# Moving one input load of a fused attention and expert block from the ScalarE queue to third place on the SyncE queue

**Profiler page.** How to read it: one execution, slowest core, us unless ns; L and a number is a source line. 1 busy time by engine, 2 the same in 40 slices (tenths; PEclk the granted TensorE clock), 3 DMA queues, 4 the chain that set the end, 5 groups by cost and what they waited for, 6 DMA issues and landing times.

```text
span 41.4 us, 920 instructions; the slowest of 8 cores (36.9 to 41.4 us)
## 1 busy us (share of the span) xinstructions
PE 33.5 (81%) x347; PEld 23.9 (58%) x347; DVE 19.2 (46%) x69; ACT 15.6 (38%) x43; POOL 10.9 (26%) x32
## 2 busy tenths in 40 slices
PE   0799207999995998939999999999999899899300
PEld 0241007999632653606258638888999678789100
DVE  1100002641006399379937005619678989746300
ACT  0860001230760663030693059402069999103000
POOL 3994003899400007100000000000583020430600
PEclk9999999999999999999999999999999999999999
DMA  0269999841000000000000000000000000000211
GB/s 0 12 133 219 278 201 274 275 177 48 0 0 0 0 0 0 0 0 0 0 0 16 0 0 0 0 16 0 0 0 0 8 0 0 0 0 0 63 32 32
DMA packets 1011, 1.84 MB, mean 45 GB/s; under 512 B 112, under 2 KB 624, under 8 KB 1008
## 3 DMA queue, kind: packets, MB, share of 16 engines
q1 hardware_dynamic: 864, 1.47, 13.4%
q10 hardware_dynamic: 144, 0.33, 3.1%
HBM read 1.67 MB, written 0.13 MB: 44 GB/s over the span
## 4 chain that ended last, share of the span: by engine, by line
PE 53%; DMA 14%; ACT 12%; issue 8%; DVE 3%; POOL 3%; POOLq 1%
DMA xq_sb<-xq_w 14%; PE ps L534 10%; PE ps L526 5%; PE ps L482 5%; PE ps L519 4%; PE ps L492 4%; ACT act L399 4%; ACT relu L393 3%; PE ps L573 2%; PE ps L467 2%; PE ps L463 2%; PE ps L472 2%; PE ps L464 2%; PE ps L564 2%; PE ps L455 2%
## 5 line engine op out<-in xcount | busy, mean ns | idle before, releaser
L374 ACT ACTIVATE probsT<-ps 128x512 f32<-128x512 f32 x8 | 4.1, 602 | 3.9 <-PE ps L526 3.9
L301 POOL TENSOR_TENSOR rstd<-var_eps,power 128x1 f32<-128x1 f32 x2 | 1.1, 572 | 12.8 <-DVE var_eps L754 12.8
L713 DVE TENSOR_REDUCE q_sb<-ps 128x3 f32<-128x384 f32 x8 | 3.9, 548 | 0.7 <-PE ps L496 0.7
L449 PE MATMUL ps<-warm 128*128 128x512 bf16 x7 | 3.2, 630 | 1.2 <-DVE warm L834 1.2
L737 DVE RECIPROCAL inv_den<-ps 128x128 f32<-128x128 f32 x2 | 1.9, 958 | 4.0 <-PE ps L534 4.0
L534 PE MATMUL ps<-probsT,keys 128*32 128x128 f32 x64 | 3.3, 275 | 0.1
L685 DVE BATCH_NORM_STATS2 stat<-ps 128x6 f32<-128x128 f32 x2 | 0.5, 298 | 5.8 <-PE ps L455 5.8
L482 PE MATMUL ps<-mask_add,ident 128*128 128x512 bf16 x8 | 3.0, 484 | 0.1
L573 PE MATMUL ps<-ncT,ffn_sb 128*128 128x128 f32 x24 | 3.1, 278 | 0.0
L534 PE MATMUL ps<-probsT,ones 128*32 128x128 f32 x64 | 2.9, 276 | 0.0
L573 PEld LDWEIGHTS ps<-ncT,ffn_sb 128*128 128x128 f32 x24 | 2.8, 192 | 0.0
(11 more groups left out here) (112 smaller groups left out, 70.2 us busy)
## 6 DMA issues: line engine op xcount, KB each, us to landing
ffn_sb<-ffn_w SPq DMA_DIRECT2D x1, 576.0 KB, 7.9
down_sb<-down_w SPq DMA_DIRECT2D x1, 384.0 KB, 8.3
cv_sb<-cv_w ACTq DMA_DIRECT2D x1, 320.0 KB, 5.8
xq_sb<-xq_w SPq DMA_DIRECT2D x1, 224.0 KB, 5.6
mask_in<-masks SPq DMA_DIRECT2D x1, 128.0 KB, 5.8
out<-x SPq DMA_DIRECT2D x2, 64.0 KB, 1.6
```

The costliest lines, as they stand in the source:

```text
L374: act_e.activation(probsT[:, j, g, :, :].rearrange("p i q -> p (i q)"), bank(j, g), ACT.Exp).then_inc(s_probs, 1)
L449: pe.matmul(bank(1, 3), warm[:, 0:P], warm[:, :], start=True, stop=True)
L713: dve.tensor_reduce(q_sb[:, j, 0, first:first + (PACKED - 1) * HEAD_ROWS + 1:HEAD_ROWS], bank(j, g, 0, PACKED * P).rearrange("p (i k) -> p ...
```

**Old kernel.**

| | before |
|---|---|
| time, median of 3 | 43.44 us (43.28 to 43.57) |
| time of the profiled execution | 43.42 us |
| its span, slowest core (core 7) | 41.4 us |
| spans of cores 0 to 7 | 39.3, 40.6, 39.7, 40.1, 40.2, 36.9, 36.9, 41.4 us |
| PE busy, core 7 | 33.5 us (81%) |
| DVE, ACT, POOL busy | 19.2, 15.6, 10.9 us |
| largest step in the chain of work that ended last | the load of `xq`, 14% |

**Task.**

```python
x = x + jnp.tanh(g_xattn[0]) * attention(value=ctx, key=ctx, query=layernorm(x), mask, Wv, bv, Wk, bk, Wq, bq, Wo, bo)
x = x + jnp.tanh(g_ffn[0]) * experts(layernorm(x), gate_weight, gate_bias, up, down, shared_up, shared_down)
...
v, k, q = value @ Wv.T + bv, key @ Wk.T + bk, query @ Wq.T + bq     # 16 heads of 8
scores = jnp.where(mask == 0, -1e9, einsum('bhqd,bhkd->bhqk', q, v) / sqrt(8))
out = einsum('bhqk,bhkd->bhqd', softmax(scores), k)   # then @ Wo.T + bo
...
# experts: sigmoid router in 2 groups, best 2 of 8 experts, relu(h)^2 of inner size 64 each,
# plus a shared expert of inner size 256
```

**Modification.** The load of `cv` is issued by SP, third, behind `xq` and the masks and ahead of `ffn`, in place of ACT. What waits for it is unchanged.

```diff
         def _(sp):
             sp.dma_start(xq_sb[:, :], xq_w[:, :]).then_inc(s_xq, 16)
             sp.dma_start(mask_in[:, :, :], masks[:, :, :]).then_inc(s_masks, 16)
+            sp.dma_start(cv_sb[:, :], cv_w[:, :]).then_inc(s_cv, 16)
             sp.dma_start(ffn_sb[:, :], ffn_w[:, :]).then_inc(s_ffn, 16)
             sp.dma_start(down_sb[:, :], down_w[:, :]).then_inc(s_down, 16)
...
-
-            act_e.dma_start(cv_sb[:, :], cv_w[:, :]).then_inc(s_cv, 16)
 
             act_e.wait_ge(s_warm, 1)
             act_e.activation(table[:, :], warm[:, 0:1], ACT.Exp).then_inc(s_table, 1)
```

**Forecast.** The prediction took the kernel's start as bound by its loads; xq's gain mostly spent on cv, summing to 0.15 us gained to 0.4 us lost on the late cores, so no change: 43.4 us, between 42.8 and 44.0 us.

**After the run.** Change in run time: +1.6%.

| | before | after |
|---|---|---|
| time, median of 6 each | 43.50 us (43.13 to 44.12) | 44.22 us (43.85 to 44.68) |
| ratio to the kernel before | | 1.0155 (95% interval 1.0079 to 1.0231) |
| time of the profiled execution, its slowest core's span | 43.42, 41.4 us | 43.85, 42.0 us |
| PE, DVE, ACT, POOL busy, slowest core | 33.5, 19.2, 15.6, 10.9 us | 33.8, 19.2, 15.6, 10.9 us |

The account below looks back on a forecast made before the run.

Parts of the forecast that it names:

- The step that failed: Load of cv: behind 672 KB it lands at 7.0 us in core 7, 0.4 us later, 0.15 us ahead of first use.
- the choice of cores: Sum worked out on late cores 7 and 3: between 0.15 us gained and 0.4 us lost.
- Its 0.70 us of PE work: PE's work on xq at the start: 0.70 us moves ahead of the wait for cv, xq landing about 1 us earlier.
- The issue by ScalarE that went away: ACT's issue of the cv load: its 0.40 us goes away but is on no path that sets the end.
- The counter-case: Start of projections: slow cores begin up to 0.4 us earlier, longer at faster matmul rate, 42.8 us; over 1% faster: 0.27.

**Why the prediction was wrong.**

The forecast was 43.4 us, no change, between 42.8 and 44.0 us. The measured time is 44.22 us against 43.50 us, ratio 1.0155.

**The main cause.** Issuing cv (the context with the value and key weights) third instead of on a queue of its own moves its issue from 0.79 to 1.69 us, and it then crosses the engines while they move little: 127 and 138 GB/s on the mean of the cores from 4 to 5 and from 5 to 6 us, where they moved 248 and 233 before. It lands at 7.2 us in the median core where it landed at 5.8 us, and PE's first use of it comes 1.1 us later on the mean of the cores. Everything from the scaled queries to the end takes the same 28.6 us in every core of both kernels, or a tenth more, so the span grows by 1.2 us on the mean; it grows by 0.6 us in the slowest core. With cv second instead of third on the same queue, issued at 1.22 us, it landed at 5.0 us and the kernel took 0.951 of its time before, about half of that gain, by the traces, through a faster matmul rate. Still second but issued at 1.67 us, it landed at 6.6 us (0.983 by medians). Third behind a small transfer on the other queue, but issued at 1.23 us, it landed at 5.4 us (0.940). So most of the delay goes with the time of the issue. (These runs were made apart from the traces of the change; the two last named were made side by side, and there 0.45 us of issue time made 1.3 us of landing.) The last 0.6 us to the 7.2 us of the changed kernel may be what the masks ahead of it add, close to the 0.4 to 0.5 us that their 128 KB take at 250 to 300 GB/s; that is an estimate, and no run shows it alone.

**The step that failed** is the one on cv's landing: that with 672 KB in front it lands where the masks landed before, at 7.0 us in core 7, 0.15 us ahead of its first use. It landed at 7.6 us there. The step took one rate for all bytes. After the change the engines of that core moved 133 and 62 GB/s from 4 to 6 us, where the same stretch had 239 and 249 before, so the bytes ahead didn't set the landing. Two runs made side by side show the same: with a transfer of only 8 KB ahead of cv, which moves its issue to 1.70 us, cv landed at 7.0 us; with 128 KB more in the transfer ahead, and the issue left at 1.22 us, at 5.9 us. In core 3, the other late core, the same step said 7.7 us and missed the other way: cv landed at 6.3 us, and that core's span shrank from 40.1 to 38.1 us.

**A second error lay in the choice of cores.** The loss was worked out for the two late cores, 7 and 3. In cores 0, 2, 5 and 6 cv had landed at 4.7 to 5.2 us; after the change it landed there at 6.7 to 7.6 us. Before, two cores spanned only 36.9 us; after, seven of eight span 40.3 to 42.0 us, and any of them can be the slowest: in the six executions after the change it was core 7, 3, 4, 4, 1 and 2.

**What was right.** xq (x with the query weights), alone on the engines, lands sooner, as forecast, and by more: at 3.8 instead of 6.4 us in core 7, where 1 us was expected. Its 0.70 us of PE work did move ahead of the wait for cv, which is why 1.0 us of later landing in core 7 cost only 0.44 us of later first use. The issue by ScalarE that went away was on no path.

**The counter-case**, 42.8 us through a faster matmul rate or a sooner cv, didn't come about: PE's idle time only moved from ahead of xq to ahead of cv (2.07 and 2.35 us in core 7), and from the first use of cv to the scaled queries the cores needed 4.6 us on the mean before and 4.7 after. With five matmuls that nothing reads put in the idle time, the same stretch took 3.2 us and the kernel 0.985 of its time before, though cv landed as late; so the rate is worth 1.5 us, but not what the change cost.

**The rival that fell** is the loss of the second queue. With cv on ScalarE's queue but issued at 1.67 us, as late as after the change, it landed at 9.5 us and the kernel took 1.110 of its time before.

**What stays open** is what makes the rate fall. With ffn (576 KB, issued behind cv) held back until cv had landed, cv landed at 6.1 us instead of 7.2, but the mean rate from 4 to 5 us was 133 GB/s, as low as the 127 after the change. The fall has no fixed place in time either: with 128 KB more in the transfer ahead of cv it came a microsecond later (255 GB/s from 4 to 5 us, 114 from 5 to 6) than with cv second and nothing added (155 and 197). The Trainium skill, page "DMA: Bandwidth & Descriptors", section "Latency and other measured facts", puts an access to the chip's memory at 0.2 us on average and 2 us at high load. Packets of up to 2.0 us after the change fit the second figure, but one of 3.4 us in the run with the small transfer ahead of cv doesn't; no run here varied the load of the other cores, so this wasn't shown.

**What to carry to other kernels.**

When the first loads of all cores start together, order and time of issue can decide more than bytes: put the load that starts the long chain out within the first issues, and what is needed later (here the masks) behind it. A landing can't be had by dividing bytes by one rate; look at the GB/s of each microsecond and at single packets, and ask which load will cross a stretch of low rate. Judge a change to the loads on all cores, because the cores with slack are the ones that lose it. And check the clock column against the time of matmuls of one shape, as it can read 1.00 where no record stands.

**What the runs showed of the hardware that was not expected.**

- An issue later by 0.45 us moved a landing by 1.6 us (5.0 to 6.6 us, median core), with the same queue, order and bytes; against a run made beside it, which had 8 KB more ahead on the other queue, by 1.3 us.
- Single packets of 2,560 bytes, 102 ns each when unhindered, took up to 1,959 ns after the change, while the mean rate of the eight cores halved from 4 to 6 us (127 and 138 GB/s, after 258 from 3 to 4 us). Before the change no microsecond from 3 to 8 us had less than 217 GB/s.
- Two loads issued together on two queues landed nearly together, with 128 packets per core each: xq (224 KB) and cv (320 KB) at 6.4 and 6.6 us, cv (320 KB) and ffn (576 KB) at 9.6 and 9.7 us, in core 7. The gap was at most 0.3 us in 15 of 16 cases, 0.8 us in core 4 before the change. A queue of its own made the smaller one wait for the larger.
- TensorE, idle for 2.45 us in core 5, dropped to the half clock soon after (granted clock 0.71 from 7 to 8 us, 0.50 after) and ran the projections at it; with the idle time filled by five matmuls of 128x512 it ran them at the full clock.
- The clock column reads 1.00 ahead of a core's first clock record. In core 7 before the change a pair of 128x128 matmuls took 0.63 us there, the half rate, against 0.39 us at full.
